# Second feed-forward layer and output projection as three float32r products each, with rows of three blocks on chip

### What does this kernel compute?

```python
def _L0_attn_ref(hidden_states, ...):
    residual = hidden_states
    hs = _layernorm(hidden_states, ln_w, ln_b)
    attn = _mamba2(hs, W_in, dt_bias, A_log, D, norm_w, W_out)
    #   _mamba2 ends with:
    #   yg = y * silu(z)
    #   yn = yg * rsqrt(mean(yg * yg, -1, keepdims=True) + EPS) * norm_w     (512 wide)
    #   return yn @ W_out                                                    (512 x 256)
    mlp = jax.nn.gelu(hs @ fc1_w + fc1_b, approximate=True) @ fc2_w + fc2_b  # 256 -> 1024 -> 256
    return attn + mlp + residual
...
x = x + _layernorm(_L0_attn_ref(_layernorm(x), ...))
x = x + _layernorm(_L0_ffn_ref(_layernorm(x), ...))
```

### What was edited?

The fc2 and output weights are split once, in block 0, into a float32r high part (ScalarE) and the rest (VectorE); the norm weight goes into the output weights there. The gelu output is written as float32, copied to a float32r high part by ScalarE, and GpSimd subtracts to get the low part; the turned scan output gets its high part on ScalarE and its low part on VectorE. Each float32 matmul of 256 columns becomes three float32r ones. The output projection moves behind the fc2 products of its chunk, that of a block's last chunk into the next block, and `finish_a` and `finish_b` move with it. The selection matmul now contracts over 128 rows, of which 104 are zero, instead of 24. To make room, `xa` holds three blocks of rows; the finished rows of blocks 0 to 4 go to DRAM and come back after the last fc1, and the second layer takes its blocks in the order 5, 6, 7, 0 to 4.

```diff
+RING = 3
...
+    x1_dram = nc.dram_tensor("mixed_x", ((NT - RING * CH) * P, DM), F32, kind="Internal").ap()
...
-        xa = sb("xa", [P, NT, DM])
+        xa = sb("xa", [P, RING * CH, DM])
...
-        late = sa("late", [P, (KF + DI // P) * DM])
-        fc2_s = late[:, 0:KF * DM].rearrange("p (k n) -> p k n", k=KF)
-        wout_s = late[:, KF * DM:].rearrange("p (k n) -> p k n", k=DI // P)
         split_h = sa("split_h", [P, 2 * KD * TB], F32R)
         hr = split_h[:].rearrange("p (a k n) -> p a k n", a=2, k=KD)
         win_s = sa("win_s", [P, KD, XBD + P])
-        sel_b = sa("sel_b", [3 * NH, NH, P], BF16)
+        hsT = sa("hsT", [P, KD, TB])
+        sel_b = sa("sel_b", [P, NH, P], BF16)
...
-        mid = sa("mid", [P, 2 * KF * TB])
-        gT = mid[:, 0:KF * TB].rearrange("p (f t) -> p f t", f=KF)
-        sel_f = gT[0:3 * NH, 0:NH * P // TB, :].rearrange("p k t -> p (k t)")
+        with nc.sbuf_tensor("mid", [P, 3 * KF * TB], F32) as mid:
+            pass
+        g32 = mid[:, 2 * KF * TB:].rearrange("p (f t) -> p f t", f=KF)
+        g_hi = sa("g_hi", [P, KF, TB], F32R)
+        between = sa("between", [P, KF * TB])
+        g_lo = sa("g_lo", [P, KF, TB], F32R)
+        sel_f = mid[0:3 * NH, 0:NH * P]
 
         dtw = sa("dtw", [P, 14, CH, NH])
         parts = sa("parts", [P, CH, 3, NH], BF16)
-        partsT = sa("partsT", [3 * NH, CH, P], BF16)
+        partsT = sa("partsT", [P, CH, P], BF16)
...
+        fc2_w = mid[:, 2 * KF * TB:2 * KF * TB + KF * DM].rearrange("p (k n) -> p k n", k=KF)
+        wout_w = mid[:, 2 * KF * TB + KF * DM:2 * KF * TB + (KF + DI // P) * DM].rearrange("p (k n) -> p k n", k=DI // P)
...
-        ynT = sa("ynT", [P, DI // P, P])
+        yn_r = sa("yn_r", [P, 2, DI], F32R)
...
+        fc2_r = sa("fc2_r", [P, 2, KF, DM], F32R)
+        wout_r = sa("wout_r", [P, 2, DI // P, DM], F32R)
         first_part.close()
+
+        xa_rest = sb("xa_rest", [P, (NB - RING) * CH, DM])
+
+        def x1_place(n):
+
+            return n % RING if n >= NB - RING else RING + n
+
+        def x1_of(t):
+
+            at_ = x1_place(t // CH) * CH + t % CH
+            return xa[:, at_, :] if at_ < RING * CH else xa_rest[:, at_ - RING * CH, :]
+
+        def x_of(t):
+
+            return xa[:, t // CH % RING * CH + t % CH, :]
...
+                if i >= RING:
+                    b = i - RING
+                    sp.wait_ge(x1_ready, (b + 1) * CH)
+                    sp.dma_start(x1_d[:, b * CH:(b + 1) * CH, :], xa[:, b % RING * CH:(b % RING + 1) * CH, :]).then_inc(s_x1, 16)
+                    sp.wait_ge(s_x1, (b + 1) * 16)
+                sp.dma_start(xa[:, i % RING * CH:(i % RING + 1) * CH, :], x_d[:, i * CH:(i + 1) * CH, :]).then_inc(s_x, 16)
...
+            for b in range(NB - RING):
+                sp.dma_start(xa_rest[:, b * CH:(b + 1) * CH, :], x1_d[:, b * CH:(b + 1) * CH, :]).then_inc(s_x1l, 16)
...
-            sp.wait_ge(vf_ready, CH)
-            sp.wait_ge(hi_ready, NB + WEIGHT_SPLITS)
+            sp.wait_ge(o_done, NB * CH)
...
+                pe.wait_ge(ynl_ready, i * 4 + c + 1)
                 for k in range(DI // P):
-                    mm = pe.matmul(OB[c % 2][:, 0:DM], ynT[:, k, :], wout_s[:, k, :], start=False, stop=(k == DI // P - 1))
+                    t = slice(k * P, (k + 1) * P)
+                    pe.matmul(OB[c % 2][:, 0:DM], yn_r[:, 0, t], wout_r[:, 0, k, :], start=False, stop=False)
+                    pe.matmul(OB[c % 2][:, 0:DM], yn_r[:, 0, t], wout_r[:, 1, k, :], start=False, stop=False)
+                    mm = pe.matmul(OB[c % 2][:, 0:DM], yn_r[:, 1, t], wout_r[:, 0, k, :], start=False, stop=(k == DI // P - 1))
                 mm.then_inc(o_done, 1)
...
+                if i > 0:
+                    out_proj(i - 1, CH - 1)
...
-                pe.wait_ge(s_fc2, 16)
-                pe.wait_ge(s_wout, 16)
+                if i == 0:
+                    pe.wait_ge(w2_hi, KF + DI // P)
+                    pe.wait_ge(w2_lo, KF + DI // P)
...
-                        if c > 0:
-                            out_proj(i, c - 1)
                     if c == 0:
-                        pe.wait_ge(gelu_ready, i * 8 + 8)
+                        pe.wait_ge(ghi_ready, i * 8 + 8)
+                        pe.wait_ge(glo_ready, i * 8 + 8)
                     if c >= 2:
                         pe.wait_ge(o_used, i * 4 + c - 1)
                     for k in range(KF):
-                        mm = pe.matmul(OB[c % 2][:, 0:DM], gT[:, k, c * P:(c + 1) * P], fc2_s[:, k, :],
-                                       start=(k == 0), stop=False)
+                        t = slice(c * P, (c + 1) * P)
+                        pe.matmul(OB[c % 2][:, 0:DM], g_hi[:, k, t], fc2_r[:, 0, k, :], start=(k == 0), stop=False)
+                        pe.matmul(OB[c % 2][:, 0:DM], g_hi[:, k, t], fc2_r[:, 1, k, :], start=False, stop=False)
+                        pe.matmul(OB[c % 2][:, 0:DM], g_lo[:, k, t], fc2_r[:, 0, k, :], start=False, stop=False)
+                    if 0 < c < CH - 1:
+                        out_proj(i, c - 1)
...
-                out_proj(i, 3)
+            out_proj(NB - 1, CH - 1)
...
+            dve.wait_ge(pool_init, 2)
+            dve.tensor_copy(sel_b[0:3 * NH, :, :].rearrange("p h m -> p (h m)"), sel_f).then_inc(dve_init, 1)
...
+            def finish_a(i, c):
+
+                t = i * CH + c
+                ch.link(dve.tensor_scalar(ub[:], x_of(t), mv1[:, t, 0:1], rs1[:, t:t + 1],
+                                          ALU.subtract, ALU.mult))
+                ch.link(dve.tensor_tensor(ub[:], ub[:], rw[:, R_FB:R_FB + DM], ALU.add))
+                dve.wait_ge(o_done, i * 4 + c + 1)
+                dve.tensor_tensor(o[:], OB[c % 2][:, 0:DM], ub[:], ALU.add).then_inc(o_used, 1)
+                dve.wait_ge(o_used, i * 4 + c + 1)
+                ch.link(dve.bn_stats(st3[:], o[:]))
+                dve.bn_aggr(mv3[:], st3[:]).then_inc(st3_ready, 1)
+
+            def finish_b(i, c):
+                t = i * CH + c
+                dve.wait_ge(r3_ready, i * 4 + c + 1)
+                ch.link(dve.tensor_scalar(ub[:], o[:], mv3[:, 0:1], r3[:, 1:2], ALU.subtract, ALU.mult))
+                ch.link(dve.tensor_tensor(x_of(t), x_of(t), ub[:], ALU.add))
+                dve.bn_stats(stf[:, c, :], x_of(t)).then_inc(x1_ready, 1)
+                dve.wait_ge(x1_ready, t + 1)
+
+            def low_y(i, c):
+
+                dve.wait_ge(ynt_ready, i * 4 + c + 1)
+                dve.tensor_tensor(yn_r[:, 1, :], (X[0] if c < 3 else W[2])[:, :], yn_r[:, 0, :].bitcast(F32),
+                                  ALU.subtract).then_inc(ynl_ready, 1)
...
+                if i > 0:
+                    finish_a(i - 1, CH - 1)
                 take_ct(i, 1)
...
                 ch.link(dve.tensor_tensor(V[8], V[2], V[7], ALU.mult))
+                if i > 0:
+                    finish_b(i - 1, CH - 1)
...
+                if i == 0:
+                    for k in range(KF):
+                        dve.wait_ge(w2_hi, k + 1)
+                        dve.tensor_tensor(fc2_r[:, 1, k, :], fc2_w[:, k, :], fc2_r[:, 0, k, :].bitcast(F32),
+                                          ALU.subtract).then_inc(w2_lo, 1)
+                    for k in range(DI // P):
+                        dve.wait_ge(w2_hi, KF + k + 1)
+                        dve.scalar_tensor_tensor(wout_r[:, 1, k, :], wout_w[:, k, :], nrw[:, k:k + 1],
+                                                 wout_r[:, 0, k, :].bitcast(F32), ALU.mult, ALU.subtract).then_inc(w2_lo, 1)
...
+                    if c == CH - 1:
+                        low_y(i, c - 1)
+                    if c >= 2:
+                        finish_b(i, c - 2)
                     dve.wait_ge(y_done, i * 4 + c + 1)
                     dve.wait_ge(t1_done, i * 4 + c + 1)
                     if c > 0:
                         dve.wait_ge(yg_ready, i * 4 + c)
                     dve.tensor_tensor(t2[:], t1[:], Y[:, :], ALU.add).then_inc(t2_done, 1)
-                    if c > 0:
-                        finish_a(c - 1)
+                    if 0 < c < CH - 1:
+                        low_y(i, c - 1)
                     if c < CH - 1:
                         mask(c + 1, 0)
                         mask(c + 1, 1)
@@ -994,22 +1070,26 @@
                     elif c == 0:
                         normed(0)
                     else:
-                        finish_b(c - 1)
+                        finish_a(i, c - 1)
+                finish_b(i, CH - 2)
                 if i < NB - 1:
                     take_xbd(i + 1, 0)
                     take_xbd(i + 1, 1)
                     dve.wait_ge(hst_ready, i * 2 + 4)
-                    split(hsT[:], hs_made, hr, i + WEIGHT_SPLITS + 1)
+                    split_made(hsT[:], hs_made, i + WEIGHT_SPLITS + 1)
+                    low_y(i, CH - 1)
+                    split_low(hsT[:], hs_made, hr, i + WEIGHT_SPLITS + 1)
                     take_ct(i + 1, 0)
-                finish_a(CH - 1)
```

(118 more changed lines are left out.)

### What does the profiler show before the change?

How to read it: one execution, slowest core, us unless ns; L and a number is a source line. 1 busy time by engine, 2 the same in 40 slices (tenths; PEclk the granted TensorE clock), 3 DMA queues, 4 the chain that set the end, 5 groups by cost and what they waited for, 6 DMA issues and landing times.

```text
span 985.2 us, 13847 instructions
## 1 busy us (share of the span) xinstructions
PE 911.2 (92%) x4568; PEld 692.3 (70%) x4569; DVE 621.9 (63%) x1335; ACT 379.0 (38%) x841; POOL 486.8 (49%) x639
## 2 busy tenths in 40 slices
PE   2899999999999999999999999799979999999980
PEld 2668768768768768867867767578857777777760
DVE  5577777777777777777776767678723333233486
ACT  1622622622622632532532532371123333333265
POOL 1157257256257256257157237301347777777343
PEclk9999999999999999999999999899999999999995
DMA  8200000000000000000000011061332322223586
GB/s 269 86 1 1 1 1 1 1 1 1 1 1 1 1 1 1 1 1 1 0 1 2 0 31 37 25 177 39 118 123 93 105 101 102 101 101 105 200 242 205
DMA packets 36790, 56.13 MB, mean 57 GB/s; under 512 B 4648, under 2 KB 27016, under 8 KB 36480
## 3 DMA queue, kind: packets, MB, share of 16 engines
q1 hardware_dynamic: 26843, 31.98, 10.2%
q0 software_dynamic: 7056, 19.28, 6.0%
q10 hardware_dynamic: 2836, 4.18, 1.3%
HBM read 34.98 MB, written 20.45 MB: 56 GB/s over the span
## 4 chain that ended last, share of the span: by engine, by line
PE 85%; DVE 7%; ACT 4%; DMA 1%; issue 1%; POOL 1%; SPq 0%; DVEq 0%; ACTq 0%; POOLq 0%
PE W L725 9%; PE W L452 8%; PE W L453 6%; PE W L454 6%; PE Y L567 6%; PE W L590 6%; PE O L590 5%; PE Y L778 3%; PE O L778 3%; PE I L547 3%; PE O L439 3%; PE W L439 3%; PE X L445 2%; PE X L532 2%; ACT ynT L1303 2%; PE O L670 2%
## 5 line engine op out<-in xcount | busy, mean ns | idle before, releaser
L926 DVE TENSOR_TENSOR_SCAN mid<-X,ident 128x512 f32<-128x512 f32 x64 | 78.3, 1224 | 48.7 <-PE X L532 48.7
L725 PE MATMUL W<-w_s,he_sh 128*128 x300 | 101.5, 460 | 1.7 <-ACT he_sh L1389 1.7
L1545 POOL DMA_INDIRECT xl<-normed_x,gidx x75 | 73.6, 982 | 31.6 <-issue 20.4
L1559 POOL DMA_INDIRECT routed_y<-ob,sidx x72 | 71.1, 988 | 27.2 <-issue 19.2
L1163 DVE TENSOR_TENSOR he_sh<-he_sh,W 128x176 f32<-128x176 f32 x74 | 25.1, 339 | 87.7 <-ACT he_sh L1380 84.2
L452 PE MATMUL W<-split_h,split_w 128*128 128x512 f32 x176 | 77.3, 439 | 3.3 <-ACT split_h L1268 3.3
L1310 ACT ACTIVATE ygn<-yg 128x512 f32<-128x512 f32 x32 | 20.2, 630 | 139.0 <-POOL yg L1514 139.0
L725 PEld LDWEIGHTS W<-w_s,he_sh 128*128 128x128 f32 x300 | 56.7, 190 | 22.2 <-issue 2.4
L1504 POOL TENSOR_TENSOR S<-S,dec 128x512 f32<-128x512 f32 x32 | 33.3, 1039 | 77.6 <-PE I L547 77.5
L453 PE MATMUL W<-split_h,split_w 128*128 128x512 f32 x176 | 69.8, 396 | 0.0
L454 PE MATMUL W<-split_h,split_w 128*128 128x512 f32 x176 | 69.1, 392 | 0.0
(11 more groups left out here) (285 smaller groups left out, 2261.5 us busy)
## 6 DMA issues: line engine op xcount, KB each, us to landing
yl<-routed_y SPq DMA_DIRECT2D x32, 256.0 KB, 3.6
xa<-x SPq DMA_DIRECT2D x8, 512.0 KB, 3.5
out<-xa SPq DMA_DIRECT2D x32, 128.0 KB, 2.8
w_s<-w SPq DMA_DIRECT2D x1, 2816.0 KB, 9.5
shared_y<-yst SPq DMA_DIRECT2D x10, 256.0 KB, 2.1
sl<-shared_y SPq DMA_DIRECT2D x20, 128.0 KB, 4.1
normed_x<-v SPq DMA_DIRECT2D x4, 512.0 KB, 3.2
normed_x<-hs_sh SPq DMA_DIRECT2D x4, 512.0 KB, 2.8
```

The costliest lines, as they stand in the source:

```text
L725: mm = pe.matmul(bk[:, 0:w], xT[:, k, :], w12_s[:, k, cols], start=(k == 0), stop=(k == KD - 1))
L926: dve.tensor_tensor_scan(L[:, h, :], X[(h + 1) % 2][:, :], ident4[:, :, :].rearrange("p c t -> p (c t)"), 0.0, ALU.mult, ALU.add).then_inc ...
L1545: pool.indirect_dma_start(xl[:, n % XL, :], None, xn_dram, column(gidx, min(n, SJ - 1))).then_inc(s_g[n % XL], 16)
L1559: pool.indirect_dma_start(yr_dram, column(sidx, n), ob[:, n % 4, :], None).then_inc(s_sc[n % 4], 16)
```

### What were the times without the change?

| | before |
|---|---|
| time, median of 3 | 986.75 us (986.25 to 990.08) |
| profiled execution: its own time, its span | 986.97 us, 985.2 us |
| granted TensorE clock, mean | 0.981 |
| busy: PE / DVE / ACT / POOL | 911.2 / 621.9 / 379.0 / 486.8 us |
| chain that ended last | PE 85%, DVE 7%, ACT 4%, DMA 1%, issue 1%, POOL 1% |

### What happened to the run time?

Slower: a run takes 1.9% more time than it did.

| | before | after |
|---|---|---|
| time, median of 4 | 988.41 us (986.25 to 990.18) | 1006.68 us (1005.29 to 1010.58) |
| ratio to before, 95% interval | | 1.0194 (1.017 to 1.0218) |
| profiled execution: its own time, its span | 986.97 us, 985.2 us | 1005.29 us, 1003.2 us |
| granted TensorE clock, mean | 0.981 | 0.965 |
| start of the second layer's first transposes | 629.29 us | 646.60 us |

What follows compares the result with a forecast made beforehand. The prediction took TensorE to bound the first layer. From 986.75 us it took 31 (shorter products) and 4 (selection matmul), added 3 (type turns), 5 (weight conversion) and 6 (GpSimd and VectorE): 966 us, range 948 to 984.

Steps and rivals of the forecast that it cites:

- The step that failed: GpSimd's eight subtractions a block, after its operation at 350.47, were to end just before TensorE needs them for fc2.
- the 8.3 us: Forecast length of GpSimd's eight subtractions in a block, at 1.04 us each.
- the first chunk's state scaling: GpSimd's scaling in chunk 0, pushed back by its subtractions; with VectorE's extra subtraction counted at 0.75 us a block, 6 us.
- VectorE's extra subtraction: One more VectorE operation in every chunk; counted together with the delayed state scaling at 0.75 us a block, 6 us.
- TensorE's price: In fc2 and output projection, three float32r products take 0.35 to 0.375 us against 0.44; 31 us less, or 25.
- the forecast danger of 0.17 us per product: Strongest way to be slower: weight loads hold 256-column float32r products, 27 us added, about 1024 us; chance of slower 0.11.
- The turns between float32 and float32r: New type switches on TensorE, once a chunk at about 0.1 us, 3 us added.
- The selection matmul: In fc1, 128 rows instead of 24 give back about 0.1 us 64 times, 6 us, or nothing; 4 us counted.
- Block 0's weight conversion: Converting weights ahead of block 0's gelu, on ScalarE and VectorE, was to add about 5 us once.

### Why was the prediction wrong?

It forecast 966 us and a faster kernel; the time is 1006.68 us, 1.9% more than before.

**The main cause** is GpSimd. The change gives it eight subtractions of 128x512 per block, 83.5 us in all, ahead of its part in the chunks. With them alone taken out, and TensorE's work unchanged, the kernel takes 978.6 us instead of 1006.7, less than the kernel before. Eight GpSimd operations of the same size and place, put alone into the old kernel, cost it 12.6 us (1.0131, 1.0113 to 1.0149). In the changed kernel the subtractions delay the scaling of the state in chunk 0 by 3.6 us and with it the chain state, `t2`, `yg`, `ygn` to TensorE's transposes in chunk 1, where TensorE waits 2.8 us in six of eight blocks and in four of them then runs at half clock for up to 6 us: chunk 1 to 2 takes 12.4 to 15.1 us in these blocks, where 9.6 would do.

The step that failed is "they end near 361 us, just before TensorE asks for them at 364.62". It has two errors. The size: 1.04 us was the price of an operation with a broadcast operand; two full operands take 1.28 us at the median and 1.33 on average, a row of 1.27 us for such an operation stood in the same trace, and 1.6 us of other GpSimd work, which the 8.3 us do not hold, lies between the second and the third. Together that is 12 us from the first start to the end instead of 8.3 (365.3 to 377.25 in block 4). The deadline: it is not the fc2 product that sets it, which waits for them 0.2 us at most, but the next thing in GpSimd's own program, the state's scaling, which began at 361.20 us in the kernel before, as soon as its input was ready. The transposes of chunk 1 have only about 1 us of slack behind that chain (3.6 us late makes a wait of 2.8). The prediction did see that the subtractions push the first chunk's state scaling back, but priced this, together with VectorE's part, at 0.75 us a block, 6 us; GpSimd's share alone is 28. The other half, VectorE's extra subtraction, was feared for nothing: without it the kernel takes 1006.98 us.

The Trainium skill (GPSIMD Engine Reference, 4.1 Engine selection) says that VectorE takes elementwise work with two inputs about twice as fast as GpSimd. The trace agrees: the same kind of subtraction on a tile of the same size takes 0.68 us on VectorE, where one operand lies in PSUM, and 1.28 on GpSimd.

**TensorE's price** was right. Three float32r products of 256 columns take 0.354 to 0.363 us in place of 0.444, as forecast (0.35 to 0.375), 0.118 to 0.121 us each; the forecast danger of 0.17 us per product, set by weight loads, did not come. The turns between float32 and float32r are the 0.1 us a chunk that were counted: the first fc2 product of chunk 1 is followed after 0.22 us, the others after 0.12. But 31.5 us less of busy time are no gain where TensorE is not what others wait for.

**The selection matmul** was undersized: with 128 instead of 24 rows a step of fc1 takes 1.63 us instead of 1.90, 17 us of TensorE's time, and 4 were counted: of the three late starts about this matmul in the trace before (0.32, 0.32 and 0.34 us against 0.23) one was taken. With 24 rows put back alone the step is 1.90 us again, and the kernel takes 1010.7 us, only 4 us more, since TensorE's waits for GpSimd's chain and for the state's reset shrink by 10 us. The Trainium skill (TensorEngine Tiling (Array Packing), Key Properties) says that a change of tiling mode drains TensorE; that fits a cost that goes when the matmul is given full rows with its type unchanged, and if it is this drain, these runs put it at 0.27 us for going there and back. No trace shows the mode itself.

**Block 0's weight conversion** was forecast at 5 us. TensorE waits 7.2 us for it once, and the first chunk starts 6.9 us later.

**Left out of the sum** was what happens behind chunk 2. In the stretch from chunk 3 to the next block's first chunk TensorE has some 3 us less to do per block, and the stretch is no shorter (45.7 us at best, before 45.6). TensorE now reaches the next block's first products 1.8 us before `hsT`, because the chain from `t2` over GpSimd and ScalarE to `hsT` is as long as it was, and VectorE starts `t2` 1.1 us later than Y allows, behind `finish_b`. With `finish_b` moved behind `t2` alone the kernel takes 998.75 us instead of 1006.68, and the wait for `hsT` falls from 12.7 to 5.1 us. About half of that gain is the order's own, 0.8 to 0.9 us a block; the other half is a clock that did not fall in that run.

**Wait and clock.** In the traces the changed kernel and the one without the subtractions are 25.6 us apart (1003.2 and 977.6), and 24.5 us of this lie between chunks 1 and 2. About 17 us are the waits for `ygn`. In the two blocks whose clock stays at 1.00 behind the wait the stretch takes 12.4 us, in the four where it falls 13.8 to 15.1, 7.3 us more in all. A part of this comes back in a shorter wait in chunk 3, so that over a whole block the slow clock costs 0.7 to 2.0 us, about 4.5 us in all. The run without the subtractions has slow stretches too, in two blocks, at 1.7 us each. So the wait is the greater part of the loss and the slow clock the smaller one. Ahead of chunk 0 the wait for the state's reset is 5 us longer in all (11.6 against 6.7).

What is not settled: why the clock falls behind a wait of 2.8 us in some blocks and not in others, as no run held the clock apart from the wait. Nor was tried to make the low part of gelu elsewhere or later, so whether the products can win without loss of precision stays open.

### What carries over to other kernels?

Before work is moved to an engine that is half idle, look up what stands next in that engine's own program and when its input is ready: that is the deadline, not the moment when the result of the moved work is needed. Price the work by a row with the same number of full operands. And where the busiest engine gets faster, follow the chains that came in just in time (waits of 0.2 us, or none): they do not shorten with it and become its waits.

### What did the runs show of the hardware?

- After 2.8 us without a matmul TensorE's granted clock was 0.50 for 6 us in block 3, and fc2's products took 0.213 us each against 0.118 at full clock; after the same wait in block 4 the window behind it shows 0.62. In blocks 1 and 5 (2.90 and 2.82 us), and in all six blocks with `finish_b` moved (2.8 to 2.9 us), it stayed at 1.00.
- A bf16 matmul over 24 rows between float32r matmuls over 128 rows costs 0.27 us more than the same over 128 rows (a step of 1.90 us against 1.63).
- VectorE's reset of the state, 128x512 int32, took 0.67 us in the kernel before and without GpSimd's subtractions, and 1.39 us (median) beside them. In block 0 it began 0.05 us ahead of a subtraction: it took 0.67 us and the subtraction 1.75 instead of 1.28.
